# Banded attention on one core: K and V shifted instead of Q and the output, two channels of x per lane, scores on 64x32 parts of the array

### What is the reference?

```python
g = x.reshape(B, T, F, 32, C // 32)
m = mean(g, axis=(1, 2, 4)); s = var(g, axis=(1, 2, 4))
n = ((g - m) / sqrt(s + 1e-5)).reshape(B * T, F, C)
q, k, v = split(n @ w_in.T + b_in, 3)            # 4 heads of 64
scores = einsum('bhid,bhjd->bhij', q, k) / sqrt(64)
scores = where(abs(i - j) <= 16, scores, -inf)
o = einsum('bhij,bhjd->bhid', softmax(scores), v)
y = x + o @ w_out.T + b_out
```

### Which lines change?

The blocks now all have queries at multiples of 32, and the keys of a block begin 16 tokens before them: K is projected from the shifted tokens, V's second copy is shifted the other way, and the halo of the output goes. Q is projected first, into banks 0 and 1, then K into banks 2 and 3. A lane of x holds two neighbouring channels (2p, 2p+1) instead of p and p+128, so a normalisation group has one mean and one factor per lane for both, and the operations that make x's high part and low part do both halves at once; a load of x moves runs of 64 channels where it moved runs of 32. Scores are one product per head and block, contracting over the 64 lanes of the head and writing 32 partitions; the quarter of the partitions is the head number, exclusive-or 1 for the second half of the blocks, and blocks of the two halves alternate. `q_sb` loses its zeros and is written by one operation per half instead of two.

```diff
 def block_order(ring):
-    wide = ring // KB
-    odd = [((KB * a - BAND) % ring, (KB * a - QB) % ring) for a in range(wide)]
-    even = [(KB * a + BAND, KB * a) for a in range(wide)]
-    return odd + even
+    return [(q0, q0) for half in range(2) for q0 in range(QB * half, ring, KB)]
...
-    x_blocks = x.rearrange("b r s c -> (b r s) c").rearrange("(m n i) (k f j) -> f i m k n j", n=NB, i=QB, k=KH, j=QB)
+    x_blocks = x.rearrange("b r s c -> (b r s) c").rearrange("(m n i) (f j k) -> f i m n j k", n=NB, i=QB, k=KH, j=QB)
...
-        q_sb = sb("q_sb", [P, KH, NB, 2, QB])
+        q_sb = sb("q_sb", [P, KH, NB, QB])
...
+        def quarter(h, s):
+            return h ^ s
...
-                for blk, (q0, k0) in enumerate(BLOCKS):
+                for blk in [HB * (n % 2) + n // 2 for n in range(NB)]:
+                    q0, k0 = BLOCKS[blk]
                     s, e = blk // HB, blk % HB
-                    place = (q0 + HALO) % RING // QB
-                    for two in range(KH):
-                        last = mm(ps_s[2 * QB * two:2 * QB * (two + 1), s, e],
-                                  q_sb[:, two, place].rearrange("p a b -> p (a b)"),
-                                  window(k_sb[:, two], k0, KB))
+                    for h in range(HEADS):
+                        lanes = slice(D * (h % 2), D * (h % 2 + 1))
+                        at = QB * quarter(h, s)
+                        last = mm(ps_s[at:at + QB, s, e], q_sb[lanes, h // 2, q0 // QB],
+                                  window(k_sb[lanes, h // 2], k0, KB))
                 last.then_inc(s_done, 1)
...
-                for s, v in enumerate((v_odd, v_even)):
+                for s, v in enumerate((v_even, v_odd)):
...
-                                      probT[:, s, i, h])
+                                      probT[:, s, i, quarter(h, s)])
...
-                pe.wait_ge(halo_made, pair.counts())
+                pe.wait_ge(olo_made, pair.counts(KH))
...
+                    project_q(t + 1, batch_of(t + 1, b))
                     project_k(t + 1, batch_of(t + 1, b))
-                    project_q(t + 1, batch_of(t + 1, b))
...
-                for k in range(KH):
-                    act.activation(xT[:, pair.slot(2), 0, k, HALO:], x_turn[:, k], ACT.Identity,
-                                   bias=neg_mean[b][:, k:k + 1]).then_inc(xhi_made, 1)
+                act.activation(xT[:, pair.slot(2), 0, :, HALO:], x_turn[:], ACT.Identity,
+                               bias=neg_mean[b][:, 0:1]).then_inc(xhi_made, 1)
...
-                    for h in range(2):
-                        lanes = slice(D * h, D * (h + 1))
-                        act.activation(q_sb[lanes, m, :, h], ring_bank[2 + m][lanes].rearrange("p (a b) -> p a b", b=QB),
-                                       ACT.Identity, bias=bq[lanes, m:m + 1], scale=QSCALE).then_inc(q_kept, 1)
+                    act.wait_ge(qk_done, pair.over(1) * 4 + m + 1)
+                    act.activation(q_sb[:, m], ring_bank[m][:].rearrange("p (a b) -> p a b", b=QB),
+                                   ACT.Identity, bias=bq[:, m:m + 1], scale=QSCALE).then_inc(q_kept, 1)
...
-            def halo(pair):
-                pool.wait_ge(olo_made, pair.counts(KH))
-                stand_alone(pool, pool_idle, pair)
-                pool.tensor_copy(oT[:, :, :, RING:RING + HALO], oT[:, :, :, 0:HALO]).then_inc(halo_made, 1)
...
-                dve.transpose(x_turn[:].rearrange("p k t -> p (k t)"),
-                              xr[:, pair.slot(2)].rearrange("p k n j -> p (k n j)")).then_inc(x_turned, 1)
+                dve.transpose(x_turn[:].rearrange("p k (n i) -> p k n i", i=QB),
+                              xr[:, pair.slot(2)].rearrange("p n j k -> p k n j")).then_inc(x_turned, 1)
```

More of the change, by code:

```diff
@@ L41, in constants @@
         q = (q0 + np.arange(QB)) % ring
-        k = (k0 + np.arange(KB)) % ring
+        k = (k0 - BAND + np.arange(KB)) % ring
         keep = (np.abs(q[:, None] - k[None, :]) <= BAND) & (q[:, None] // seq == k[None, :] // seq)
@@ L46, in constants @@
     size = 2 * P // GROUPS
-    average = np.kron(np.eye(P // size, dtype=np.float32), np.full((size, size), 1.0 / size, np.float32))
-    spread = np.kron(np.eye(GROUPS, dtype=np.float32), np.ones((1, size), np.float32))
+    average = np.kron(np.eye(GROUPS, dtype=np.float32), np.full((size // 2, size // 2), 1.0 / size, np.float32))
+    spread = np.kron(np.eye(GROUPS, dtype=np.float32), np.ones((1, size // 2), np.float32))
     return mask.reshape(P, -1), unit, average, spread
@@ L124, in banded_attention @@
         average = sb("average", [P, P])
-        spread = sb("spread", [GROUPS, C])
+        spread = sb("spread", [GROUPS, P])
         lanes_mean = sb("lanes_mean", [P, P])
@@ L150, in banded_attention @@
         stat = sb("stat", [P, KH, 2])
-        neg_mean = [sb(f"neg_mean{b}", [P, KH]) for b in range(B)]
-        rstd = sb("rstd", [P, KH])
+        neg_mean = [sb(f"neg_mean{b}", [P, 1]) for b in range(B)]
+        rstd = sb("rstd", [P, 1])
+        variance = sb("variance", [P, 1])
+        newton = sb("newton", [P, 1])
         t1 = sb("t1", [P, KH])
@@ L155, in banded_attention @@
         scrap = sb("scrap", [P, 1])
-        xr = sb("xr", [P, 2, KH, NB, QB])
+        xr = sb("xr", [P, 2, NB, QB, KH])
         x_turn = sb("x_turn", [P, KH, RING])
@@ L170, in banded_attention @@
         total = sb("total", [P, NB])
-        oT = sb("oT", [P, 2, KH, RING + HALO], F32R)
+        oT = sb("oT", [P, 2, KH, RING], F32R)
         ring_bank = [psum(f"ring{i}", [P, RING]) for i in range(4)]
@@ L234, in banded_attention @@
         READ_MEAN, READ_COLUMNS, READ_CHANNELS = 17, 23, 25
-        W_PARTS = [slice(C, 2 * C), slice(0, C), slice(2 * C, W3)]
+        W_PARTS = [slice(0, C), slice(C, 2 * C), slice(2 * C, W3)]
         X_LOADS = P // QB
-        Q_OPS = 2 * KH
+        Q_OPS = KH
         P_OPS = 4
@@ L356, in move_v @@
                 h = pair.slot(2)
-                sp.dma_start(v_odd[QB:P, h], v_even[0:P - QB, h]).then_inc(v_moved[h], 16)
-                sp.dma_start(v_odd[0:QB, h, 1:TT], v_even[P - QB:P, h, 0:TT - 1]).then_inc(v_moved[h], 16)
-                sp.dma_start(v_odd[0:QB, h, 0], v_even[P - QB:P, h, TT - 1]).then_inc(v_moved[h], 16)
+                sp.dma_start(v_odd[0:P - QB, h], v_even[QB:P, h]).then_inc(v_moved[h], 16)
+                sp.dma_start(v_odd[P - QB:P, h, 0:TT - 1], v_even[0:QB, h, 1:TT]).then_inc(v_moved[h], 16)
+                sp.dma_start(v_odd[P - QB:P, h, TT - 1], v_even[0:QB, h, 0]).then_inc(v_moved[h], 16)
             move_v(Pair(0))
@@ L394, in average_groups @@
                 pe.wait_ge(fin_dve, 2)
-                mm(small[:, 0:2 * KH], average[:], stat[:].rearrange("p a b -> p (a b)")).then_inc(fin_pe, 1)
+                for k in range(KH):
+                    last = mm(small[:, 0:2], average[:], stat[:, k], start=k == 0, stop=k == KH - 1)
+                last.then_inc(fin_pe, 1)
                 pe.wait_ge(fin_dve, 5)
-                mm(small[:, 8:8 + KH], average[:], t2[:]).then_inc(fin_pe, 1)
+                for k in range(KH):
+                    last = mm(small[:, 8:9], average[:], t2[:, k:k + 1], start=k == 0, stop=k == KH - 1)
+                last.then_inc(fin_pe, 1)
             def average_lanes(t):
@@ L412, in average_lanes @@
                     pe.wait_ge(fin_dve, COPIED)
-                    for k in range(KH):
-                        last = mm(small[:, 8 + 2 * k:10 + 2 * k], spread[:, P * k:P * (k + 1)], nat_cols[:])
-                    last.then_inc(fin_pe, 1)
+                    mm(small[:, 8:10], spread[:], nat_cols[:]).then_inc(fin_pe, 1)
             def three(o, l_hi, l_lo, r_hi, r_lo, k):
@@ L424, in weights_split, with project_q @@
                     pe.wait_ge(fin_dve, DEVIATIONS[b] + n)
-            def project_k(pair, b):
+            def project_q(pair, b):
                 weights_split(pair, b, 1)
-                pe.wait_ge(xlo_made, pair.counts(KH))
+                pe.wait_ge(xlo_made, pair.counts())
                 for m in range(KH):
@@ L438, in project_k @@
                         pe.wait_ge(y_kept, (pair - 3).over(1) * 2 + m + 1)
-                    turned_product(pair, b, ring_bank[m], KH + m, slice(HALO, HALO + RING))
-            def project_q(pair, b):
+                    turned_product(pair, b, ring_bank[m], m, slice(HALO, HALO + RING))
+            def project_k(pair, b):
                 weights_split(pair, b, 2)
@@ L465, in project_v @@
                 for u in range(2):
-                    pe.wait_ge(k_kept, pair.over(1) * KH + u + 1)
+                    pe.wait_ge(q_kept, pair.over(1) * KH + u + 1)
                     for n in range(2):
                         t = 2 * u + n
-                        cols = slice(HALO + P * t, HALO + P * (t + 1))
+                        cols = slice(P * t, P * (t + 1))
                         for k in range(KH):
@@ L506, in turn_p @@
                     if exists(pair + 1):
```

(45 more changed lines are left out.)

29 lines of the change are left out of this document (11 added, 18 removed).

### What does the profiler show before the change?

The page is one execution under the profiler, slowest core; times in us unless marked ns, Lnnn a source line. Parts: engine busy times, 40 slices in busy tenths (PEclk is TensorE's granted clock), DMA queues, the critical chain, the costliest instruction groups (busy, mean ns, idle before and its releaser), DMA issues.

```text
span 2198.2 us, 69793 instructions
## 1 busy us (share of the span) xinstructions
PE 2139.0 (97%) x27150; PEld 1971.1 (90%) x27150; DVE 1735.4 (79%) x2862; ACT 1419.9 (65%) x2194; POOL 371.4 (17%) x391
## 2 busy tenths in 40 slices
PE   7699999999999999999999999999999999999997
PEld 6589999999999999999899999999999999999997
DVE  8889999998888888889877677676776767767675
ACT  0166767677676766766676767667676676766764
POOL 0011111212121121111121211112111121211211
PEclk9899999999999999999999999999999999999998
DMA  9968867777777868775455455554555545555452
GB/s 391 302 150 200 190 161 164 156 170 160 167 157 165 169 153 170 157 168 136 112 130 135 124 135 132 124 136 122 137 130 125 139 121 136 128 128 139 122 133 81
DMA packets 766803, 338.22 MB, mean 154 GB/s; under 512 B 544512, under 2 KB 745888, under 8 KB 762656
## 3 DMA queue, kind: packets, MB, share of 16 engines
q1 hardware_dynamic: 766752, 337.50, 63.2%
HBM read 203.20 MB, written 67.11 MB: 123 GB/s over the span
## 4 chain that ended last, share of the span: by engine, by line
PE 94%; DMA 3%; DVE 1%; ACT 1%; issue 1%; POOL 0%; SPq 0%; POOLq 0%; DVEq 0%; ACTq 0%
PE ring L370 66%; PE ps_s L370 11%; PE ps_o L370 11%; PE ring L513 5%; DMA stat_x<-in_x 3%; PE ring L381 1%; ACT q_sb L613 0%; DVE stat_x L761 0%; ACT probT L640 0%; ACT xT L595 0%; DVE stat L787 0%; DVE x_turn L832 0%; POOL res L703 0%; DVE stat_x L763 0%; DVE nat_sum L764 0%
## 5 line engine op out<-in xcount | busy, mean ns | idle before, releaser
L370 PE MATMUL ring<-xT,w_hi 128*128 128x512 f32 x2048 | 652.3, 400 | 13.8 <-DVE w_lo L816 7.9
L370 PEld LDWEIGHTS ring<-xT,w_hi 128*128 128x128 f32 x2048 | 376.0, 189 | 100.3 <-DVE w_lo L816 8.0
L649 ACT ACTIVATE oT<-ps_o,b_in 128x512 fp32r<-128x512 f32 x256 | 162.2, 685 | 421.2 <-PE ps_o L370 421.2
L370 PE MATMUL ring<-xT,w_lo 128*128 128x512 f32 x1024 | 404.5, 395 | 0.0
L822 DVE SCALAR_TENSOR_TENSOR xT<-x_turn,neg_mean,xT 128x512 fp32r<-128x512 f32 x256 | 215.9, 884 | 231.9 <-ACT xT L595 231.9
L370 PE MATMUL ring<-wo_hi,oT 128*128 128x256 f32 x2048 | 391.3, 285 | 2.5 <-POOL oT L709 2.5
L703 POOL TENSOR_TENSOR res<-res,b_out 128x1024 f32<-128x1024 f32 x128 | 307.3, 2401 | 485.8 <-DMA res<-in_x 353.6
L370 PE MATMUL ring<-w_hi,xT 128*128 128x256 f32 x2048 | 384.3, 281 | 0.0
L613 ACT ACTIVATE q_sb<-ring,bq 64x512 f32<-64x512 f32 x512 | 349.8, 683 | 28.0 <-PE ring L370 15.4
L370 PEld LDWEIGHTS ring<-w_hi,xT 128*128 128x128 f32 x2048 | 323.5, 188 | 6.1
L370 PEld LDWEIGHTS ring<-wo_hi,oT 128*128 128x128 f32 x2048 | 322.0, 189 | 2.7 <-POOL oT L709 2.7
(11 more groups left out here) (73 smaller groups left out, 2782.0 us busy)
## 6 DMA issues: line engine op xcount, KB each, us to landing
xr<-in_x SPq DMA_DIRECT2D x512, 128.0 KB, 4.0
res<-in_x SPq DMA_DIRECT2D x128, 512.0 KB, 4.5
out<-res SPq DMA_DIRECT2D x128, 512.0 KB, 3.2
v_odd<-v_even SPq DMA_DIRECT2D x128, 384.0 KB, 3.5
stat_x<-in_x SPq DMA_DIRECT2D x32, 1024.0 KB, 7.7
nat_x<-in_x SPq DMA_DIRECT2D x64, 512.0 KB, 5.3
v_odd<-v_even SPq DMA_DIRECT2D x128, 96.0 KB, 3.1
v_odd<-v_even SPq DMA_DIRECT2D x128, 32.0 KB, 2.9
```

The costliest lines, as they stand in the source:

```text
L370: return pe.matmul(o, l, r, start=start, stop=stop)
L649: act.activation(oT[:, 0, k, 0:RING], ps_o[:, k], ACT.Identity, bias=b_in[:, 2 * KH + k:2 * KH + k + 1]).then_inc(ohi_made, 1)
```

### How long did it take before?

| | value |
|---|---|
| median of 3 runs | 2200.75 us (2200.51 to 2202.52) |
| the profiled execution's own time | 2200.01 us |
| its span | 2198.2 us |
| granted TensorE clock, mean | 0.993 of full speed |
| TensorE matmul busy | 2139.0 us (97%), 27150 instructions |
| VectorE busy | 1735.4 us (79%) |
| ScalarE busy | 1419.9 us (65%) |
| GpSimd busy | 371.4 us (17%) |

### Did it help?

The kernel now needs 1.7% less time.

| | before | after |
|---|---|---|
| median | 2200.63 us (4 runs, 2200.29 to 2202.52) | 2164.93 us (4 runs, 2160.27 to 2165.59) |
| after / before | | 0.9834, 95% interval 0.9819 to 0.9849 |
| the profiled execution's span | 2198.2 us | 2163.8 us |
| first start of scores | 114.6 us | 117.6 us |

The kernel became 1.66% faster, 35.7 us, where 2115 us was forecast. These are the lines of the page after: the engines, the granted clock by slice, the instruction queue, the scores' group.

A forecast was written before the change was run, and what follows sets the result against it. TensorE was taken to bound the kernel; scores at 1.15 us plus 0.1 us for the layout change, instead of 1.92 us, would save 0.67 us a step, 86 us in 128 steps, giving 2115 us, range 2075 to 2380 us.

The forecast's parts named there:

- The reckoning: Scores on TensorE: an instruction holds its part for some 59 ns, so eight parts give 59 / 8 = 7 ns as floor.
- The guess of 9 ns on average: Scores on TensorE: the 128 instructions were expected to follow at some 9 ns, 1.15 us a step.
- a chance of 0.52: Whole kernel: chance given to faster by over 0.2%; within 0.2% got 0.06 and slower 0.42.
- the branch at 2445 us: Scores on TensorE: starts no closer than 30 ns, scores 3.84 us, 246 us more in all; slower had chance 0.42.
- The step that failed: Scores to V products: 1.92 us becomes 1.25 us, saving 0.67 us a step, 86 us in 128 steps.
- the change of layout before the V products: Between scores and V products on TensorE: put at 0.1 us a step.
- the rival in the prediction: Scores on TensorE: small products can't start faster than 30 ns, whatever part; about 2445 us, slower given 0.42.

### Why was the prediction right in kind and wrong in size?

**The main cause.** The kernel is faster because score products on 64x32 parts run on up to eight parts of TensorE's array at once, and TensorE sets the end. First to last start of a step's scores fell from 1.863 to 1.269 us though the instructions doubled from 64 to 128. With the scores put back alone, the changed kernel took 2193.4 us; with the scores' part alone, the kernel before took 2173.0 us (before: 2200.4 us beside it). With the same 128 instructions ordered so that only four parts are used in turn, it took 2197.9 us, 0.9992 of before (0.9982 to 1.0001), though it had the rest of the change in it: without the eight parts nothing is left of the gain.

**What was right.** TensorE bounds the kernel, and the scores are what counts. ScalarE lost 212 us of busy time for almost nothing: everything else in the change (shifted K and V, paired channels, no halo) gave 6 us when measured without the scores, 0.05 us a step, which shows as an output projection of 2.74 instead of 2.79 us. What in that layout shortens it was not isolated; neither was the lighter copy of Q, which went with the scores in these runs. The reckoning that a float32 instruction of 64 columns holds its part for about 59 ns and that eight parts would allow a start every 7 ns was borne out: the first 32 starts of a step's scores come eight to 56 ns (80 in the first round). The guess of 9 ns on average, against a measured 10.0 ns, was a little low. That the time fell and did not rise was called with a chance of 0.52, little more than a toss. The trace of the kernel before could have settled it: the prediction says that no row shows instructions closer than 30 ns, but read start by start, that kernel's scores come in pairs 7 ns apart, a pair every 58 or 59 ns, and 30 ns is only their mean. So TensorE could start small products far closer than 30 ns, and the branch at 2445 us was already ruled out.

**The step that failed.** The prediction put 0.1 us on the change of layout before the V products, and 1.15 us on the scores, neither from a row, so 0.67 us saved a step and 86 us in all. A looped step saved 0.34 us (16.12 to 15.78). Term by term, in medians:

| term | forecast | measured |
|---|---|---|
| scores, first to last start | -0.77 us | -0.59 us |
| from the last score to the first V product | +0.1 us | +0.19 us (0.052 to 0.241; in looped steps 0.16 to 0.29) |
| the V products themselves | 0 | +0.05 us |
| the rest of the step | 0 | -0.05 to -0.01 us |

The forecast's 0.77 us starts from 1.92 us, which hold the 0.05 us of the border before. Medians of the parts need not add up to the mean step; the step itself saved 0.34 us in the mean and 0.35 us in the median.

*The rate.* It is not one number. After the first 32 starts at most two come every 16.7 ns (10.1 ns each in the mean), and 128 starts take 1.27 us where eight parts alone would allow 128 x 7 = 0.90 us. With score products that stream half the keys the later starts had the same ceiling (8.8 ns in the mean), and weight loads were seen two in 7 ns, so neither the array nor the loads set that ceiling. By elimination it is the supply of instructions to the array, of which a stock is used up after 32 starts; the profile names no wait there. One more sign of it: TensorE came to the wait instructions behind the scores 0.51 us before the last score started, after the change 0.09 us before it, with four parts in turn 0.22 us and with half the keys 0.06 us: the closer the scores follow one another, the less it runs ahead. This is the milder form of the rival in the prediction (TensorE can't start small products faster than seen): it exists at 8.3 ns, not at 30.

*The border.* In the changed kernel's unrolled steps 0.146 us pass from the last score to the first V product, wherever no stop falls there. That is the change from 64x32 to 128x64 parts. Interleaving scores and V products in halves gave 0.146 us at every such border and 0.152 us at the border back, and the same interleaving in the kernel before, with one layout for both, 0.022 us. The Trainium skill, in "TensorEngine Tiling (Array Packing)", section "Key Properties", says that changing the tiling mode, not just the tile, drains the TensorE; the traces agree, and put 0.12 us on it (0.146 - 0.022). The V products' own 0.05 us go with the stop at the border, whatever causes it: in the kernel before, too, they take 1.863 us from first to last start instead of 1.815 in the three steps in which they begin after a stop.

The other 0.06 to 0.2 us stand in looped steps alone. There the counts in V's waits are worked out in registers, and the trace has two or three register instructions and a semaphore wait ahead of the V products, 95 to 100 ns from one to the next: the border takes 0.21 us in the steps with two, 0.31 us in those with three, 0.27 us in the mean. In the kernel before they begin 0.51 us ahead of the last score start and are over by then; after the change they begin 0.09 us ahead of it, so most of them stand behind the scores. With four parts in turn, where the scores are slower, they begin 0.22 us ahead and the border takes 0.146 us with two, 0.17 to 0.22 us with three. So the faster the scores, the more of these instructions is left behind them, and part of the gain is given back. No run took the register instructions out, but the unrolled steps have the same scores (1.269 us) and the same waits without them, and pay nothing beyond the 0.146 us.

**The unrolled steps and the start.** Nothing in the forecast had these. The looped steps saved 48 x 0.344 + 62 x 0.339 = 37.5 us, but the 16 unrolled steps of the two long stretches cost 1.3 us more than before instead of saving 5 (eleven stops of 0.7 to 1.7 us in the middle of V products, labelled "issue", nine of them in unrolled steps), and the first scores start 3.0 us later. That leaves 33.2 of the 34.4 us by which the profiled spans differ. The instruction queue moved 48 packets and 0.79 MB where it had moved 37 and 0.61 MB, and the same stops came with the scores' part alone (48 packets). With the scores put back there were 37 packets and none in the V products. So they come with the longer TensorE program, and as they are only in code that runs for the first time, fetching instructions is the likely cause; it was not tested by itself.

The later start has three parts. The first group average begins 1.4 us later (95.9 instead of 94.5 us), a time that moved between 93.7 and 95.9 us from run to run. From there to the first projection it is 10.4 instead of 9.7 or 9.8 us in every run with the changed start, in which each group average takes four matmul instructions instead of two; that this is the reason was not tested. From the first projection to the first score it is 11.3 instead of 10.3 us: the granted clock rose from 0.50 (1.2 GHz) to 1.00 (2.4 GHz) at 112.3 instead of 107.9 us, in both after TensorE had begun the projections (106.3 and 104.3 us), so more of them ran at the lower one.

**The range.** It ran from 2075 to 2380 us and held 2164.9. It was that wide only because the prediction had to reach towards a branch at 2445 us, so that the time lies inside says little for it.

### What carries over to other kernels?

Small products placed so that neighbours in the program use different rows and different columns of the array run side by side, and the order in the program decides, for with the same instructions in another order the gain was 0. Count four prices against it: the start rate once the instructions held ahead are used up (8.3 ns each at best here, 10.1 in the mean), 0.12 us for every change of layout, some 0.1 us for each register instruction of a wait in a loop that a fast phase leaves behind it, and longer code where steps are unrolled. Read the starts of the kernel before one by one ahead of the change: a mean of 30 ns hid pairs 7 ns apart. Read a phase's rate from start to start, first to last, and its border apart, since an average over both hides which of them to mend.

### What did the runs show of the hardware that was not expected?

- Score starts on 64x32 parts are 7 ns apart for 32 instructions, whenever scores begin (for each batch of 64 anew where scores and V products are interleaved in halves), then at most two every 16.7 ns. The Trainium skill, in "TensorE: Matmul & The Clock Gate", section "Wait — 56ns, not 53.3ns?", says that start to start never drops below about 25 ns, however few the columns. Here starts on different parts of the array are 7 ns apart, so that floor does not hold between parts.
- A part is held for 56 ns per round in float32 with 64 columns, with four parts (four starts per 56 ns) as with eight (eight starts per 56 ns); with two parts it is two starts per 58 or 59 ns.
- A border between two kinds of product takes 0.022 us (0.052 us where waits stand at it) without a change of layout and 0.146 to 0.152 us with one. The change from the V products back to the whole array took 0.152 us in all kernels.
- Register instructions for the waits of a loop follow one another at 95 to 100 ns on TensorE. They cost nothing where TensorE comes to them 0.51 us ahead of the last score start, and 0.06 to 0.2 us a step where it comes to them 0.09 us ahead.
- Twice as many instructions for one phase brought stops of 0.7 to 1.7 us in code that ran for the first time, and none in later turns of the loops.
